# A language-model tower: another order of the calls in each engine's program, two more filler products

**Profile.** How to read it: one execution, slowest core, us unless ns; L and a number is a source line. 1 busy time by engine, 2 the same in 40 slices (tenths; PEclk the granted TensorE clock), 3 DMA queues, 4 the chain that set the end, 5 groups by cost and what they waited for, 6 DMA issues and landing times.

```text
span 135.4 us, 2390 instructions; the slowest of 8 cores (131.5 to 135.4 us)
## 1 busy us (share of the span) xinstructions
PE 108.2 (80%) x780; PEld 70.5 (52%) x780; DVE 108.4 (80%) x323; ACT 100.7 (74%) x162; POOL 40.5 (30%) x40
## 2 busy tenths in 40 slices
PE   0006926993999989979999999799999999999900
PEld 0006924683456344624544667555567758858800
DVE  5004579179959988989999999999968996899982
ACT  3575925698699775999999999598899799955000
POOL 3888888981000210050000049900011000008020
PEclk9999998698569999999999999999999999999995
DMA  4997997554000000000000000999800300000544
GB/s 44 251 270 87 267 209 121 69 68 61 2 0 0 0 2 0 5 0 0 0 0 0 5 0 3 159 164 173 130 3 27 128 5 0 0 5 0 152 157 155
DMA packets 7484, 9.22 MB, mean 68 GB/s; under 512 B 688, under 2 KB 6448, under 8 KB 7344
## 3 DMA queue, kind: packets, MB, share of 16 engines
q0 software_dynamic: 4032, 4.20, 21.2%
q1 hardware_dynamic: 3440, 4.87, 13.3%
HBM read 4.87 MB, written 2.10 MB: 51 GB/s over the span
## 4 chain that ended last, share of the span: by engine, by line
PE 36%; DVE 26%; issue 12%; ACT 9%; DMA 7%; POOL 6%; POOLq 1%; DVEq 1%; SPq 0%; ACTq 0%
PE OX L1114 12%; PE H L1092 9%; PE OX L1057 8%; DMA E<-table,idx 5%; DVE st L583 3%; POOL rs L346 3%; DMA head_b<-head 3%; DVE E L739 3%; PE T L1005 3%; DVE u_lo L763 2%; DVE xn L633 2%; ACT E L507 2%; POOL s_alpha L360 2%; DVE sq L785 2%; PE OX L1072 2%
## 5 line engine op out<-in xcount | busy, mean ns | idle before, releaser
L1092 PE MATMUL H<-x_hi,t 128*128 128x512 f16 x64 | 24.3, 380 | 1.1 <-ACT gf L471 0.8
L1092 PE MATMUL H<-x_lo,t 128*128 128x512 f16 x64 | 24.2, 379 | 0.0
L471 ACT ACTIVATE gf<-H,b_eff 128x512 f32<-128x512 f32 x32 | 21.1, 682 | 4.1 <-PE H L1092 3.1
L763 DVE SCALAR_TENSOR_TENSOR u_lo<-gf,g_s,u_hi 128x512 f16<-128x512 f32 x32 | 22.2, 743 | 1.6 <-ACT u_hi L480 1.6
L1114 PE MATMUL OX<-t,u_lo 128*128 128x258 f16 x96 | 21.7, 272 | 0.0
L1114 PE MATMUL OX<-t,u_hi 128*128 128x258 f16 x96 | 21.7, 274 | 0.0
L480 ACT ACTIVATE u_hi<-gf,g_s 128x512 f16<-128x512 f32 x32 | 21.1, 714 | 0.1
L336 POOL DMA_INDIRECT E<-table,idx x12 | 19.0, 1587 | 3.7 <-issue 3.4
L360 POOL TENSOR_TENSOR s_alpha<-s_low,half 128x4 f32<-128x4 f32 x4 | 4.9, 1238 | 38.1 <-DVE s_low L811 38.1
L491 ACT ACTIVATE sq<-gf 128x1024 f32<-128x1024 f32 (+1 forms) x17 | 16.2, 998 | 0.1
L343 POOL TENSOR_SCALAR rs<-mv 128x4 f32<-128x4 f32 x4 | 1.3, 320 | 45.1 <-DVE mv L588 45.0
(11 more groups left out here) (136 smaller groups left out, 219.1 us busy)
## 6 DMA issues: line engine op xcount, KB each, us to landing
E<-end_bias_b POOLq DMA_DIRECT2D x4, 512.0 KB, 9.8
out<-E SPq DMA_DIRECT2D x3, 512.0 KB, 3.3
sq<-w_l SPq DMA_DIRECT2D x1, 1024.0 KB, 7.5
w_f<-w_l SPq DMA_DIRECT2D x4, 256.0 KB, 5.3
mat<-mats SPq DMA_DIRECT2D x1, 256.0 KB, 7.7
E<-table,idx POOLq DMA_INDIRECT x16, 4.9
rows_b<-rows SPq DMA_DIRECT2D x1, 256.0 KB, 4.2
out<-E SPq DMA_DIRECT2D x1, 256.0 KB, 2.2
```

Source lines behind the costliest of these rows:

```text
L471: nc.scalar.activation(gf[:, m, :], H[m % 2][:, :], ACT.Gelu, scale=1.0 / XS, bias=b1_eff[:, m:m + 1]).then_inc(gelu_done, 1)
L763: nc.vector.scalar_tensor_tensor(u_lo[:, g % 2, m, :], gf[:, m, :], g2_s[:, m:m + 1], u_hi[:, g % 2, m, :], ALU.mult, ALU.subtract).then_i ...
L1092: last = nc.tensor.matmul(H[m % 2][:, :], t1[:, k, m * P:(m + 1) * P], x[:, g % 2, k, :], start=(k == 0 and x is x_hi), stop=(k == KD - 1 ...
```

**Timings so far.**

| what | value |
|---|---|
| time before, median of 3 (lowest to highest) | 138.31 us (137.62 to 139.3) |
| profiled execution, its own time | 137.15 us |
| its span (slowest core, core 2) | 135.4 us |
| spans of cores 0, 1, 3 | 133.5, 133.1, 132.9 us |
| spans of cores 4 to 7 | 131.7, 132.7, 131.5, 132.2 us |
| mean granted TensorE clock, core 2; the other cores | 0.948; 0.979 to 0.990 |
| busy: TensorE, VectorE, ScalarE, GpSimd | 108.2, 108.4, 100.7, 40.5 us |

**Computes.**

```python
h = take(tok_weight.T, x) + tok_bias                  # x: 8 x 2048 tokens, D = 256
n = (h - mean(h)) / sqrt(var(h) + 1e-5)
# attention: a scan over the tokens, 64 states
A = -softplus(A_log)
B = n @ WB.T + bB;  Delta = softplus(n @ Wd.T + bd)
dA = exp(A * Delta);  dB = (dA - 1) / (A + EPS) * B
Ct = shifted cumprod(dA)
s = cumsum(dB / (Ct + EPS))
h = h + (Ct * Ct * s) @ Wo.T + bo
# feed-forward: ternary weights, hidden size 1024
n = layernorm(layernorm(h)) * g1 + b1n
t = gelu(n @ ternary(w1).T + b1)
h = h + (layernorm(t) * g2 + b2n) @ ternary(w2).T + b2
```

**Patch.** No call is added, taken away or given other arguments, but for one keep_warm(2) more on TensorE. The order of the calls changes on GpSimd (the gathers), ScalarE, VectorE and TensorE, and HI_ACT, the list that says in which order ScalarE makes the high parts, follows. TensorE's hidden_shift comes after project(1) instead of before turn1(1). The diff, cut:

```diff
-HI_ACT = ((0, 0), (0, 5), (0, 2), (0, 1), (0, 4), (0, 6), (0, 3), (1, 2), (1, 1), (0, 7), (1, 4), (1, 0), (1, 3), (1,
...
+HI_ACT = ((0, 1), (0, 0), (0, 4), (0, 2), (0, 5), (0, 3), (0, 6), (1, 1), (1, 0), (1, 3), (0, 7), (1, 5), (1, 4), (1,
...
-            gather(0); gather(2); gather(3); gather(1); gather(4); gather(5); gather(6); gather(7); gather(10)
-            gather(11); gather(9); gather(14); gather(8); gather(13); gather(12); gather(15)
+            gather(1); gather(0); gather(2); gather(4); gather(3); gather(5); gather(12); gather(6); gather(7)
+            gather(8); gather(9); gather(11); gather(10); gather(13); gather(14); gather(15)
...
-            lay_bias(1); softplus_of_a(0); softplus_of_a(1); softplus_of_a(2); lay_bias(2); lay_bias(3)
-            weight_sums(0); round_weights(0); whole_weights(0); log_variance1(0, 2); log_variance1(2, 2)
-            log_variance1(4, 2); rough_deviation1(0, 2); rough_deviation1(2, 2); rough_deviation1(4, 2); copy_xt(0)
+            lay_bias(1); softplus_of_a(0); weight_sums(0); softplus_of_a(1); softplus_of_a(2); lay_bias(2)
+            lay_bias(3); round_weights(0); log_variance1(0, 2); log_variance1(2, 2); log_variance1(4, 2)
+            rough_deviation1(0, 2); rough_deviation1(2, 2); rough_deviation1(4, 2); whole_weights(0); copy_xt(0)
             weight_sums(1); decay_input(0); soft_abs(0); log_variance1(6, 2); soft_exp(0); rough_deviation1(6, 2)
-            soft_log(0); input_term(0); round_weights(1); decay(0); step_decay(0); log_decay(0); square_decay(0)
-            rough_inverse(0); copy_xt(1); log_variance1(8, 4); whole_weights(1); rough_deviation1(8, 4)
-            decay_input(1); input_term(1); soft_abs(1); log_variance1(12, 2); log_variance1(14, 2); soft_exp(1)
-            rough_deviation1(12, 2); rough_deviation1(14, 2); soft_log(1); normalise1(8, 4); step_decay(1); decay(1)
-            copy_xt(2); copy_xt(3); log_decay(1); rough_inverse(1); input_term(2); square_decay(1); decay_input(2)
...
+            soft_log(0); round_weights(1); input_term(0); decay(0); step_decay(0); log_decay(0); square_decay(0)
+            rough_inverse(0); copy_xt(1); whole_weights(1); decay_input(1); input_term(1); soft_abs(1)
+            log_variance1(8, 4); log_variance1(12, 2); log_variance1(14, 2); rough_deviation1(8, 4)
+            rough_deviation1(12, 2); rough_deviation1(14, 2); soft_exp(1); soft_log(1); normalise1(8, 4); decay(1)
+            copy_xt(2); copy_xt(3); square_decay(1); log_decay(1); rough_inverse(1); step_decay(1); input_term(2)
+            decay_input(2); soft_abs(2); soft_exp(2); soft_log(2); high_x(0, 0); step_decay(2); copy_sums(); decay(2)
...
-            constants(); gains(0); weight_scale(0); add_token_bias(0); weight_inverse(0); add_token_bias(1)
-            add_token_bias(2); add_token_bias(3); stats1(0, 2); stats1(2, 2); stats1(4, 2); aggregate1(0, 2)
-            aggregate1(2, 2); aggregate1(4, 2); half_square1(0, 2); half_square1(2, 2); half_square1(4, 2)
-            attention_constants(0); newton_error1(0, 2); newton_error1(2, 2); newton_error1(4, 2)
-            inverse_deviation1(0, 2); inverse_deviation1(2, 2); inverse_deviation1(4, 2); gains(1); normalise1(0, 2)
-            normalise1(2, 2); stats1(6, 2); column_part(0); normalise1(4, 2); input_gain(); attention_constants(1)
-            aggregate1(6, 2); attention_constants(2); attention_constants(3); column_rest(0); attention_constants(4)
-            clip(0); weight_scale(1); half_square1(6, 2); gains(2); column_part(1); weight_inverse(1); gains(3)
-            newton_error1(6, 2); column_rest(1); step_sizes(0); sum_steps(0); inverse_deviation1(6, 2)
-            column_part(2); carry_steps_low(0); normalise1(6, 2); carry_bias(0); stats1(8, 4); step_input(0)
-            aggregate1(8, 4); gains(4); correct(0); reciprocal(0); terms(0); stats1(12, 2); sum_terms(0)
-            stats1(14, 2); half_square1(8, 4); carry_terms_low(0); aggregate1(12, 2); aggregate1(14, 2)
-            newton_error1(8, 4); state_out(0); inverse_deviation1(8, 4); shift1(8, 4); clip(1); step_sizes(1)
-            half_square1(12, 2); half_square1(14, 2); sum_steps(1); newton_error1(12, 2); newton_error1(14, 2)
-            carry_steps_low(1); inverse_deviation1(12, 2); carry_steps_high(1); inverse_deviation1(14, 2)
-            carry_bias(1); normalise1(12, 2); normalise1(14, 2); residual(0); residual(1); stats2(0); stats2(1)
-            step_input(1); aggregate2(0); correct(1); reciprocal(1); terms(1); sum_terms(1); carry_terms_low(1)
-            normalise2(0); carry_terms_high(1); state_out(1); step_sizes(2); low_x(0, 0); sum_steps(2)
-            carry_steps_low(2); hidden_shift_sum(); carry_steps_high(2); hidden_bias(); carry_bias(2); residual(2)
-            residual(3); low_x(0, 1); stats2(2); stats2(3); aggregate2(1); correct(2); step_input(2); reciprocal(2)
-            normalise2(1); terms(2); sum_terms(2); carry_terms_low(2); carry_terms_high(2); low_x(1, 0); state_out(2)
-            mask_w2(); end_bias(); low_x(1, 1); low_hidden(0, 0); residual(4); residual(6); add_squares(0, 2)
-            add_squares(0, 4); low_hidden(0, 1); low_hidden(0, 2); low_hidden(0, 3); low_hidden(0, 4); residual(5)
-            residual(7); stats2(4); stats2(5); stats2(6); stats2(7); aggregate2(2); aggregate2(3); low_hidden(0, 5)
-            low_hidden(0, 6); low_hidden(0, 7); normalise2(2); normalise2(3); low_x(2, 0); low_hidden(1, 0)
-            low_hidden(1, 1); turn_squares(0); low_x(2, 1); low_hidden(1, 2); add_squares(1, 2); add_squares(1, 4)
-            variance_scale(0); variance_scale(1); hidden_sum(0, 0); hidden_sum(0, 2); low_x(3, 0); low_hidden(1, 3)
-            low_hidden(1, 4); centre(0, 0); centre(0, 1); centre(0, 2); centre(0, 3); variance_scale(2)
-            turn_squares(1); low_hidden(1, 5); low_hidden(1, 6); square_mean(0); add_squares(2, 2); variance(0)
-            low_hidden(1, 7); low_x(3, 1); floor_variance(0); finish(0, 0); finish(0, 1); finish(0, 2); finish(0, 3)
-            low_hidden(2, 0); low_hidden(2, 1); low_hidden(2, 2); low_hidden(2, 3); low_hidden(2, 4)
-            add_squares(2, 4); hidden_sum(1, 0); hidden_sum(1, 2); centre(1, 0); centre(1, 1); centre(1, 2)
-            centre(1, 3); low_hidden(2, 5); low_hidden(2, 6); low_hidden(2, 7); low_hidden(3, 0); low_hidden(3, 1)
...
-            low_hidden(3, 2); low_hidden(3, 3); hidden_sum(2, 0); low_hidden(3, 4); add_squares(3, 2)
-            hidden_sum(2, 2); centre(2, 0); centre(2, 1); centre(2, 2); turn_squares(2); centre(2, 3); square_mean(1)
-            add_squares(3, 4); square_mean(2); variance(1); variance(2); floor_variance(1); floor_variance(2)
-            low_hidden(3, 5); low_hidden(3, 6); low_hidden(3, 7); finish(1, 0); finish(1, 1); finish(1, 2)
-            finish(1, 3); finish(2, 0); finish(2, 1); finish(2, 2); finish(2, 3); hidden_sum(3, 0); hidden_sum(3, 2)
-            centre(3, 0); centre(3, 1); square_mean(3); turn_squares(3); variance(3); floor_variance(3); centre(3, 2)
-            centre(3, 3); finish(3, 0); finish(3, 1); finish(3, 2); finish(3, 3)
+            constants(); add_token_bias(0); column_part(0); gains(0); weight_scale(0); column_rest(0); input_gain()
+            gains(1); gains(2); gains(3); weight_inverse(0); add_token_bias(1); add_token_bias(2); add_token_bias(3)
+            stats1(0, 2); stats1(2, 2); stats1(4, 2); aggregate1(0, 2); aggregate1(2, 2); aggregate1(4, 2)
+            half_square1(0, 2); half_square1(2, 2); half_square1(4, 2); newton_error1(0, 2); inverse_deviation1(0, 2)
+            newton_error1(2, 2); newton_error1(4, 2); inverse_deviation1(2, 2); inverse_deviation1(4, 2)
+            normalise1(2, 2); normalise1(4, 2); normalise1(0, 2); column_part(1); attention_constants(0)
+            attention_constants(1); column_rest(1); attention_constants(2); attention_constants(3); clip(0)
+            stats1(6, 2); gains(4); aggregate1(6, 2); weight_scale(1); attention_constants(4); half_square1(6, 2)
+            weight_inverse(1); newton_error1(6, 2); step_sizes(0); sum_steps(0); inverse_deviation1(6, 2)
+            carry_steps_low(0); normalise1(6, 2); carry_bias(0); stats1(8, 4); stats1(12, 2); correct(0)
+            reciprocal(0); step_input(0); aggregate1(8, 4); aggregate1(12, 2); terms(0); sum_terms(0); column_part(2)
+            stats1(14, 2); carry_terms_low(0); aggregate1(14, 2); state_out(0); hidden_shift_sum()
+            half_square1(8, 4); half_square1(12, 2); newton_error1(8, 4); variance_scale(0); half_square1(14, 2)
+            inverse_deviation1(8, 4); newton_error1(12, 2); newton_error1(14, 2); shift1(8, 4); step_sizes(1)
+            sum_steps(1); inverse_deviation1(12, 2); inverse_deviation1(14, 2); carry_steps_low(1)
+            carry_steps_high(1); carry_bias(1); normalise1(12, 2); normalise1(14, 2); residual(0); residual(1)
```

(106 more changed lines are left out.)

7 lines of the change are left out of this document (removed).

**After the run.** Change in run time: +1.3%.

The change makes the kernel slower: 138.94 us (median of 20 runs, 137.96 to 139.64) against 137.70 us (median of 20 runs, 135.79 to 139.3), with a ratio of 1.0133 and a 95% interval of 1.0097 to 1.0169. A ratio can thus stand above the quotient of the two medians, which is 1.009 here. The first three runs of the kernel before, from which the prediction started, had a median of 138.31 us; with twenty it is 0.6 us lower.

A forecast was written before the change was run, and what follows sets the result against it. From about 50 us to the end of the second products a three-engine pipeline with TensorE full, which no order shortens. Middle -0.6, tail -0.4, front +0.2 give -0.8 us: 138.3 to 137.5 us, range 135.7 to 139.3.

The forecast's parts named there:

- The middle: From about 50 us, the three-engine pipeline before the tail: TensorE's wait for quad 2's x_lo shortens, 0.6 us better.
- The front: Before TensorE's full stretch: quad 0 normalised 0.4 us later, bias copies later, small calls shed; 0.1 to 0.3 us worse.
- a coin that might fall either way: Slowest core's clock, 0.83 from 30 to 50 us: may go either way, two more fillers lean to good; no size.
- two more fillers: They fall into a wait and lean the clock a little to the good side; no size of their own.
- the wait for quad 2's x_lo: Middle, TensorE waits 0.9 us for VectorE: 2.0 us taken out before x_lo, 1.4 us put in, giving 0.6 us.
- The tail: The kernel's end: turn_squares(2) no longer between two centres, the last product's wait for po goes; about 0.4 us better.
- The last product's wait for po: Tail: the last product waits about 0.4 us on po, and that goes.
- fills a wait for alpha: Tail: finish(2,3) after the last centres fills a wait for alpha; no size of its own.
- The strongest way to slower: Late bias copies and gathers, log_variance1(8,4), project(2) 1.5 us later, low clock: 140.0 us; slower by over 1% 0.18.

**Why the prediction was wrong.**

The forecast was 137.5 us, 0.8 us less than before; the kernel became slower (138.94 against 137.70 us in the medians of 20 runs, 1.3% by the ratio). The range held the time, the direction was wrong.

The main cause of the outcome is twofold: TensorE's first projection, project(0), runs at 1.2 instead of 2.4 GHz, for all or a part of it, on every core, which costs 1.7 us, and the store of the third quad now leaves together with the last ones, which costs 1.1 us at the end. The middle, where the forecast looked for its gain, gave 0.9 us. Between the profiled executions, in medians of the cores, the start of project(2) moved by +1.9 us, the way from there to the last first product by -0.9, from there to the last second product by -0.1, from there to the last finish by +0.5, and from there to the last landing by +1.1: together 2.5 us. Over the timed runs the clock's share is smaller, as the kernel before loses it on some cores too: fourteen more fillers ahead of the turning of quad 0 take 1.6 us off the changed kernel's slowest core and 0.8 us off that of the kernel before.

The front was put at 0.1 to 0.3 us worse. This is one of the two steps that failed: project(2) started 1.9 us later (44.22 against 42.29 us). I had seen that quad 0 would wait for the normalising of tiles 4 and 5 and called it 0.4 us; it was 0.6 us in the median. More important, I treated the clock as a coin that might fall either way, leaning to the good side for two more fillers, which stand behind project(0) and could not help it. TensorE already idled 1.5 to 3.5 us ahead of turn1(0), the turning of quad 0 that project(0) needs, and its clock fell on the two cores with 3.4 and 3.5 us. The new order made the idle time 3.3 to 5.2 us, and all eight cores of the profiled execution ran project(0) slow, in 3.4 instead of 1.95 us (median). With fourteen more fillers there, which compute nothing that is read, project(0) took 1.95 us on all cores, project(2) started at 42.52 us, and the median slowest core fell from 137.2 to 135.6 us (with the fillers in the kernel before, from 135.0 to 134.2). Of the 80 cores in the ten profiled executions, the 26 that idled up to 2.02 us ran project(0) in 1.95 us, and the 32 that idled over 3.3 us all ran it slow; between, 9 of 22 kept the high clock. Which calls made the idle time long enough is less clear: with quad 0's four tiles normalised first again and nothing else put back, TensorE still idled 3.8 us (median) and the spans did not shrink, and the landing of the gathers moves it by as much. The first normalise itself comes 0.3 us later in the new order, and no run separates why.

The middle was put at 0.6 us better, by the wait for quad 2's x_lo, the low part of its turned values. The mechanism was right: that wait of 0.9 us is gone. The size was a little too small. From the start of project(2) to the last first product the changed kernel needs 74.45 instead of 75.35 us, and the difference is the same on every core, with a late front or with the fillers.

The tail was put at 0.4 us better. This is the other step that failed; it became 1.5 us worse. The last product's wait for po, VectorE's part of the result, fell only from 0.4 to 0.2 us. And the sentence that finish(2,3), the last call of quad 2 on VectorE, "fills a wait for alpha" looked at VectorE alone: it does fill it, but quad 2's store of four tiles waits for that call. The landing came 3.8 instead of 2.7 us after the last finish, and moving this one call alone in the kernel before made it 3.7 us. Put back alone in the changed kernel, it made the landing 2.6 us and the last finish 0.4 us later, and the spans 0.4 us shorter. Another 0.5 us went between the last second product and the last finish, as low_hidden and add_squares calls moved there; with VectorE's last calls in the old order (and the fillers in) it was gone, but TensorE then needed 0.8 us more for the last second products. With the fourteen fillers in both kernels the last finish ends at 129.9 us in the changed one and at 130.0 us in the one before, and the whole of the 1.7 us that remain between their spans lies in the stores: the last landing comes 4.7 instead of 2.8 us after the last finish, of which 3.8 us is what it takes in the changed kernel without fillers, and the rest came with pairs of neighbouring cores that stored at the same moment.

The strongest way to slower named late bias copies, late gathers and a low clock on more cores, at 140.0 us, with project(2) 1.5 us late. In its numbers it was close: the seventh gather was issued at 13.4 to 14.7 us instead of 11.7 to 12.4, project(2) started 1.9 us later, and the clock fell on more cores. But of its parts only the clock shows a price. With the fillers the seventh gather was as late (13.6 to 14.6 us), and project(2) started only 0.2 us later than before the change. And the tail had no place in it. A slower kernel by over 1% had been given a chance of 0.18, too small for an order that lengthens an idle time in which two cores already fell.

Last, the base: 138.31 us was the median of three runs that scattered by 1.7 us. Against 137.7 us, a gain of 0.8 us would have been 136.9 us.

**What to carry to other kernels.**

Ahead of a burst of products, read how long TensorE stands idle on every core, not only on the slowest: here two cores of eight had already fallen to the low clock, and 1.0 us more of idle time (medians) came with the fall of all eight. Cheap fillers are worth trying first. A call that fills another engine's wait is only free if no transfer waits for it; ask which store it holds back and what that store will collide with. And measure a gain between two points that wait for each other: half a microsecond lost ahead of the first product was no loss, as the gelu behind it came no later. The time of eight cores is that of the slowest, so a cause that hits one core in eight now and then is a cost of every run.

**What the hardware showed that I had not expected.**

The same idle time did not give the same clock. Before the change one core idled 3.26 us ahead of turning quad 0 and stayed at 2.4 GHz (its first projection took 1.95 us). In the changed kernel with normalise1(0,2) and finish(2,3) both put back, one core idled 2.04 us and was at a granted clock of 0.50 from 21 to 24 us; the projection took 2.84 us. The Trainium skill, "TensorE: Matmul & The Clock Gate", section "What's actually happening", calls the point at which a kernel gets its full clock run-variable; the spread between cores here agrees.

The last block of stores left at about 345 GB/s per core both before and after the change. With the fourteen fillers in the changed kernel, six cores stored the second half of their last megabyte at some 220 GB/s (195 to 243 on core 5): the three pairs of neighbours whose last finishes ended within 0.3 us of each other. With finish(2,3) moved alone in the kernel before, one pair did, 0.37 us apart. Their last landing came 4.6 to 5.0 us after the last finish instead of 3.5 to 3.9; that neighbours slow each other is the likely reading, and no run proves it.
